# Router on centred rows, third shared tile behind the softmax's transposes, first scaling behind the first input

### What is the reference?

```python
x = x + 0.5 * ffn(layernorm(x))      # pass 0
x = x + attention(layernorm(x))      # recurrent attention, 16 heads of 128
x = x + 0.5 * ffn(layernorm(x))      # pass 1

def layernorm(x):
    return (x - mean(x)) / sqrt(var(x) + 1e-5)

def ffn(x):                          # F = 8 experts, E = 64 routes, TOPK = 6
    scores = softmax(x @ gate_weight.T)
    w_dense = top-6 of scores, zero elsewhere
    flat = w_dense[:, inv_mapping]                    # (T, 8, 8)
    scalar = flat.sum(-1)
    soft = softmax(where(flat == 0, -1e9, flat))
    for each expert f, with w = soft[:, f]:
        xe = x + w @ mask_up_W[f].T
        gate = silu(fused_linear(xe, gate weights, w))
        up = fused_linear(xe, up weights, w)
        y += scalar[:, f] * fused_linear(gate * up, down weights, w)
    shared = (silu(x @ sh_gate_W.T) * (x @ sh_up_W.T)) @ sh_down_W.T   # 352 wide inside
    return y + shared
```

### What was edited?

The rows less their mean (`xn_ffn`) are written first, turned by TensorE, copied by ScalarE to `centredT` (the place of the second expert input) and multiplied by the gate weights. The exponential takes the inverse root as its scale, and the row's maximum is multiplied by it. The normalised rows are written as before, to the place of the first expert input, and turned behind the logits. The third shared tile is issued behind the softmax's transposes, `scale_weights(0)` behind `add_w(0)`, the first shared tile's multiply ahead of `softT`. The counts of `warm` change: 10 to 6 at the start, 18 to 7 ahead of pass 1 (18 stay ahead of the attention), in the router 1 to 10 (pass 0) and 5 to 7 (pass 1).

```diff
-WARM_START, WARM_TURNS, WARM_ROUTER, WARM_KEYS = 10, 18, (1, 5), 18
+WARM_START, WARM_TURNS, WARM_ROUTER, WARM_KEYS = 6, (18, 7), (10, 7), 18
...
+        centredT = xe[1]
+        xn_routed = xe[0].rearrange("p k t -> p (k t)").rearrange("p (n d) -> p n d", n=CHUNKS)
... ScalarE
+            def centred(q):
+                for j, n in enumerate(PASS_CHUNKS[q]):
+                    act.wait_ge(S["ln_tr_c"], CHUNKS * q + j + 1)
+                    nc.scalar.copy(centredT[:, :, n * P:(n + 1) * P], pb[n][:, 0:W].rearrange("p (k t) -> p k t", k=KT)
+                                   ).then_inc(S["ln_ev_c"], 1)
             def ffn(q):
+                centred(q)
                 layernorm(2 * q)
...
                     nc.scalar.activation(lgt[:, n, 0:NE], pb[6][:, n * NE:(n + 1) * NE], ACT.Exp,
-                                         bias=mx[:, n:n + 1]).then_inc(S["rt_exp"], 1)
+                                         bias=mx[:, n:n + 1], scale=lnv[:, 3, n:n + 1]).then_inc(S["rt_exp"], 1)
... VectorE
                 link(last)
+                if k != 1:
+                    for n in chunks:
+                        V.tensor_scalar(xn_ffn[:, n, :], x_res[:, n, :], mv[:, n, 0:1], None,
+                                        ALU.subtract).then_inc(S["ln_xc"], 1)
                 V.tensor_scalar(lnv[:, 0, c], mv[:, c, 1], 1e-5, None, ALU.add).then_inc(S["ln_var"], 1)
...
-                V.reduce_max(mx[:, c], lg, AX.X, negate=True).then_inc(S["rt_shift"], 1)
+                link(V.reduce_max(mx[:, c], lg, AX.X, negate=True))
+                V.tensor_tensor(mx[:, c], mx[:, c], lnv[:, 3, c], ALU.mult).then_inc(S["rt_shift"], 1)
...
-                if q == 0:
-                    scale_weights(0)
+                shared_hidden(0)          # the multiply of one shared tile, as in the loop before
                 low = slice(2 * GR, 3 * GR)
                 for a in range(NE // GR):
                     dve.wait_ge(S["rt_soft_hi"], 2 * q + a + 1)
                     V.tensor_tensor(softT[a][low, cols], ...)
-                for m in range(SHT):
-                    (the multiply of shared tile m)
+                for m in range(1, SHT):
+                    shared_hidden(m)
...
                 add_w(0)
+                if q == 0:
+                    scale_weights(0)
                 weigh(0)
... TensorE
             def ffn(q):
-                layernorm(2 * q)
+                centred(q)                # waits for ln_xc, two transposes per chunk, waits for ln_ev_c
...
-                        last = MM(pb[6][:, n * NE:(n + 1) * NE], xnT[:, kt, n * P:(n + 1) * P], gwT[:, kt, :],
+                        last = MM(pb[6][:, n * NE:(n + 1) * NE], centredT[:, kt, n * P:(n + 1) * P], gwT[:, kt, :],
                                   start=kt == 0, stop=kt == KT - 1)
                 last.then_inc(S["rt_logits"], 1)
+                layernorm(2 * q)
...
-                shared(SHT - 1)
                 warm(WARM_ROUTER[q], 6)
                 for a in range(NE // GR):
                     ... the softmax's transposes
+                shared(SHT - 1)
...
-                    if i >= 1:
+                    if i == 0:
+                        pe.wait_ge(S["rt_softT"], 2 * q + NE // GR)
+                    else:
                         pe.wait_ge(S["we_ev"], g)
...
-                pe.wait_ge(S["rt_softT"], 2 * q + 1)
+                pe.wait_ge(S["rt_softT"], 3 * q + 1)
                 front(0)
...
-            warm(WARM_TURNS, BG[2])
+            warm(WARM_TURNS[0], BG[2])
...
-            warm(WARM_TURNS, DG[0])
+            warm(WARM_TURNS[1], DG[0])
```

More of the change, by code:

```diff
@@ L364, in macaron_kernel @@
             "pads_made",
-            "ln_stats", "ln_var", "power_made", "ln_rs", "ln_xn", "ln_tr", "ln_ev",
+            "ln_stats", "ln_xc", "ln_tr_c", "ln_ev_c", "ln_var", "power_made", "ln_rs", "ln_xn", "ln_tr", "ln_ev",
             "rt_logits", "rt_shift", "rt_exp", "rt_wd", "rt_wdt_tr", "rt_wdt", "rt_flat", "rt_mshift",
@@ L1053, in layernorm @@
                 chunks = PASS_CHUNKS[1] if k == 2 else PASS_CHUNKS[0]
-                xn = xn_attn if k == 1 else xn_ffn
+                xn = xn_attn if k == 1 else xn_routed
                 c = slice(chunks[0], chunks[-1] + 1)
@@ L1151, in ffn, with shared_hidden @@
                     last.then_inc(S["rt_soft"], 1)
-                if q == 0:
-                    scale_weights(0)
+                def shared_hidden(m):
+                    mw = min(P, ISH - m * P)
+                    dve.wait_ge(S["sh_silu"], SHT * q + m + 1)
+                    dve.wait_ge(S["sh_up"], SHT * q + m + 1)
+                    V.tensor_tensor(shh[m][0:mw, cols], shs[m][0:mw, cols], pb[2 * m + 1][0:mw, cols],
+                                    ALU.mult).then_inc(S["sh_h"], 1)
+                shared_hidden(0)
                 low = slice(2 * GR, 3 * GR)
@@ L1522, in layernorm, with centred @@
                 pe.wait_ge(S["ln_ev"], CHUNKS * k + len(chunks))
+            def centred(q):
+                for j, n in enumerate(PASS_CHUNKS[q]):
+                    pe.wait_ge(S["ln_xc"], CHUNKS * q + j + 1)
+                    for kt in range(KT):
+                        last = nc.tensor.transpose(pb[n][:, kt * P:(kt + 1) * P], xn_ffn[:, n, kt * P:(kt + 1) * P], ident[:, :])
+                    last.then_inc(S["ln_tr_c"], 1)
+                pe.wait_ge(S["ln_ev_c"], CHUNKS * q + len(PASS_CHUNKS[q]))
             def ffn(q):
-                layernorm(2 * q)
+                centred(q)
                 chunks, steps, at = PASS_CHUNKS[q], PASS_STEPS[q], FIRST_STEP[q]
```

### What did one profiled run look like?

One profiled execution on the slowest core, in us unless ns is written; L12 is line 12 of the kernel. 1 busy time (PEld: TensorE's weight loads), 2 busy tenths in 40 slices (PEclk: granted clock), 3 DMA queues, 4 the chain that ended last, 5 costly groups with the idle time before them and its releaser, 6 DMA issues.

```text
span 370.0 us, 6335 instructions; the slowest of 8 cores (366.0 to 370.0 us)
## 1 busy us (share of the span) xinstructions
PE 337.7 (91%) x2123; PEld 298.1 (81%) x2123; DVE 250.6 (68%) x683; ACT 180.0 (49%) x377; POOL 158.3 (43%) x291
## 2 busy tenths in 40 slices
PE   5958999999997998889989999999988999979996
PEld 5747888888875888768978789888788888969995
DVE  3645554543499898978799787998876563463643
ACT  1322122102299476866669667588742773243110
POOL 8602111100005776935948539766289555003000
PEclk9889999999999899999999999999999999999999
DMA  6999996300006000242100420000101199100000
GB/s 157 218 318 328 313 330 170 101 2 0 3 2 198 7 23 0 66 164 60 28 3 2 171 57 2 1 2 2 55 4 59 67 292 291 42 3 0 2 2 14
DMA packets 13679, 32.87 MB, mean 89 GB/s; under 512 B 3408, under 2 KB 7248, under 8 KB 12112
## 3 DMA queue, kind: packets, MB, share of 16 engines
q1 hardware_dynamic: 13648, 32.47, 29.6%
HBM read 32.34 MB, written 0.13 MB: 88 GB/s over the span
## 4 chain that ended last, share of the span: by engine, by line
PE 68%; DVE 11%; ACT 9%; DMA 4%; issue 4%; POOL 2%; SPq 1%; POOLq 0%; ACTq 0%; DVEq 0%
PE pb L1622 9%; PE pb L1711 8%; PE pb L1857 7%; PE pb L1742 6%; DMA arena<-expert_w 4%; PE pb L1624 4%; PE pb L1726 4%; PE pb L1648 3%; PE pb L1647 3%; PE pb L1609 3%; PE pb L1885 2%; DVE arena L1338 2%; DVE arena L1405 2%; PE pb L1862 2%; ACT arena L776 2%
## 5 line engine op out<-in xcount | busy, mean ns | idle before, releaser
L644 POOL TENSOR_TENSOR arena<-arena 128x256 f32<-128x256 f32 x56 | 40.1, 736 | 46.3 <-ACT arena L904 28.0
L1405 DVE SCALAR_TENSOR_TENSOR arena<-pb,arena 128x255 f32<-128x255 f32 (+2 forms) x144 | 50.7, 426 | 7.3 <-ACT arena L843 7.3
L1711 PE MATMUL pb<-arena 128*128 128x192 f32 x224 | 47.1, 336 | 1.2 <-POOL arena L623 1.2
L620 POOL TENSOR_TENSOR arena<-arena 128x256 f32<-128x256 f32 x56 | 39.0, 696 | 16.5 <-PE pb L1711 16.5
L1622 PE MATMUL pb<-arena 128*128 128x256 f32 (+1 forms) x192 | 39.5, 328 | 1.1 <-DVE arena L1122 1.1
L1857 PE MATMUL pb<-xnT,arena 128*128 128x256 f32 (+1 forms) x192 | 38.3, 345 | 0.6 <-ACT xnT L703 0.6
L1711 PEld LDWEIGHTS pb<-arena 128*128 128x128 f32 x224 | 36.3, 192 | 2.7 <-POOL arena L623 2.2
L1742 PE MATMUL pb<-arena 128*128 128x128 f32 x192 | 32.5, 288 | 5.9 <-ACT arena L776 5.7
L1742 PEld LDWEIGHTS pb<-arena 128*128 128x128 f32 x192 | 26.9, 190 | 12.6 <-ACT arena L776 10.3
L1857 PEld LDWEIGHTS pb<-xnT,arena 128*128 128x128 f32 x192 | 31.6, 190 | 3.6 <-ACT xnT L703 0.9
L1622 PEld LDWEIGHTS pb<-arena 128*128 128x128 f32 x192 | 30.9, 191 | 4.2 <-issue 1.5
(11 more groups left out here) (218 smaller groups left out, 733.5 us busy)
## 6 DMA issues: line engine op xcount, KB each, us to landing
arena<-expert_w SPq DMA_DIRECT2D x12, 1088.0 KB, 18.4
arena<-head_w SPq DMA_DIRECT2D x4, 1536.0 KB, 7.8
arena<-expert_scale SPq DMA_DIRECT2D x12, 320.0 KB, 14.8
arena<-gate_w SPq DMA_DIRECT2D x4, 514.0 KB, 3.8
arena<-out_w SPq DMA_DIRECT2D x4, 512.5 KB, 5.9
arena<-route_w SPq DMA_DIRECT2D x12, 144.0 KB, 13.3
arena<-head_w SPq DMA_DIRECT2D x4, 256.0 KB, 3.8
shw<-shared_gu SPq DMA_DIRECT2D x1, 704.0 KB, 7.7
```

Source lines behind the costliest of these rows:

```text
L620: nc.gpsimd.tensor_tensor(k2[:, :, 0:2 * nb], k2[:, :, 0:2 * nb], first.unsqueeze(3).broadcast_to([P, 2, 2 * nb, m]), ALU.mult).then_inc(S ...
L644: nc.gpsimd.tensor_tensor(r2, r2, by.unsqueeze(3).broadcast_to([P, QH, nb, m]), ALU.mult).then_inc(S["kr_scaled"], 1)
L1405: V.scalar_tensor_tensor(out=whole, in0=shifted_in, scalar=small[:, hp, h, 4 * z + i:4 * z + i + 1], in1=whole, op0=ALU.mult, op1=ALU.add) ...
L1711: last = MM(bank[:, hh].rearrange("p z (n m) -> p z n m", m=m), krp[l % 2][:, h, :], later, start=True, stop=True)
```

### How long did it take before?

| what | before |
|---|---|
| median of 3 runs | 370.52 us (370.42 to 371.05) |
| profiled execution: time, span of the slowest core | 371.91 us, 370.0 us |
| spans of the 8 cores | 366.0 to 370.0 us |
| busy: TensorE, VectorE, ScalarE, GpSimd | 91%, 68%, 49%, 43% |
| chain that ended last: TensorE, VectorE, ScalarE, DMA | 68%, 11%, 9%, 4% |
| granted TensorE clock, first 5 of 40 slices, in tenths | 9, 8, 8, 9, 9 |
| pass 0 until about 83 us, pass 1 from 319.5 us | |

### Faster or slower?

The kernel now needs 0.54% less time.

| | before | after |
|---|---|---|
| median of 10 runs each | 370.79 us | 369.23 us |
| ratio, 95% interval | | 0.9946 (0.9927 to 0.9965) |
| profiled execution: time, span of the slowest core | 371.91, 370.0 us | 369.20, 367.3 us |
| spans of the 8 cores | 366.0 to 370.0 us | 363.6 to 367.3 us |

The kernel is faster by 0.54%, 2.0 us of 370.8, where 4.3 us were forecast, and the time lies above the stated range of 364.6 to 368.6 us. Each column's ten runs hold one slow run (409.06 and 403.72 us), which the ratio leaves out. The medians themselves lie only 1.6 us apart: the ratio's interval, 1.3 to 2.7 us, covers both figures.

The account below looks back on a forecast made before the run. The prediction took later work as one TensorE chain, so 3.1 us from the first feed-forward pass and about 1.2 us from the second summed to 4.3 us: 370.5 to 366.2 us, between 364.6 and 368.6 us.

Parts of the forecast that it names:

- Pass 0: the transposes end at 19.74 us, TensorE waits 3.64 us, and filling that hole gives 1.7 us, the clock another 1.7 us.: First feed-forward pass, ahead of the first expert product: third shared tile and later scaling gain 3.4 us at full effect.
- Pass 0: the router loses 0.3 us.: First pass's router: VectorE's queue and TensorE's shared tile leave little gain; 0.3 us of loss allowed, leaving 3.1 us.
- Pass 1: about 1.2 us.: Second pass's router: logits almost 2 us earlier, but exponential and shared tiles still wait, so about 1.2 us remains.
- the way to a slower kernel: Second pass: fewer warm-ups and short holes drop the clock, costing 5 to 6 us, 371.5 us; slower given 0.04.
- All later work is one chain, so the terms add.: Behind both passes' gains: all later work is one TensorE chain, so the sum is 4.3 us.

### Why was the prediction wrong?

The kernel went from 370.79 to 369.23 us in the medians, ratio 0.9946, or 2.0 us by the ratio. The main cause is the router's earlier start: with the centred router alone and TensorE kept busy the kernel took 368.31 us (ratio 0.9945), with the reordering alone 370.17 us (ratio 0.9985). A part of that gain was lost again to TensorE's lower clock in pass 1. Averaged over the cores of the profiled executions the end comes 1.9 us earlier: 0.8 us by the router of pass 0, 0.45 us by one core that waited for late weights before and on which no such wait shows after, 0.1 us by the new order in pass 0, and 0.5 us in pass 1. On the four cores that kept the upper clock pass 1 fell from 48.84 to 47.55 us; on the other four it stayed near 49.0 us. The slowest core sets the time, and in the profiled execution it was one of the latter. With warm-up products in the three holes ahead of pass 1 all eight cores took 47.55 us, and the kernel 368.19 us (ratio 0.9936).

- *Pass 0: the transposes end at 19.74 us, TensorE waits 3.64 us, and filling that hole gives 1.7 us, the clock another 1.7 us.* **This is the step that failed**, and the largest error. The rows were those of the slowest core, whose first expert's weights landed late. On the seven other cores the wait was 1.72 us, the first down projection behind it took 1.56 and not 2.80 us, and the stretch from the transposes to the first gate product took 7.06 us. After the change it takes 6.95 us. The reordering alone was measured at 370.17 us (ratio 0.9985), 0.11 us better in pass 0 on a normal core, as the third shared tile's 1.89 us take the place of the wait and the down projection then waits 0.22 us for that tile's multiply. The 3.4 us were about true of one core in eight: there the stretch fell by 3.7 us, from 10.67 us to the 6.95 us of all cores. Averaged over the cores the term was worth 0.57 us. Even that execution could gain only a part of it, since the next slowest core stood 1.6 us behind (spans of 370.0 and 368.4 us). The Trainium skill describes what hit that one core ("TensorE: Matmul & The Clock Gate", section "HAM oscillation — how this bites in real kernels"): a wait for a DMA between two bursts of products lets the clock go back, and the next burst starts low. The trace agrees for that core, where TensorE waited 3.64 us for VectorE and VectorE for the DMA: 2.80 us for six passes that take 1.56 us elsewhere.
- *Pass 0: the router loses 0.3 us.* The sign was wrong. The logits started at 6.90 to 7.13 instead of 9.66 to 9.94 us, and the softmax's transposes at 18.78 instead of 19.57 us on average. How much of this is the router's can't be said to better than some tenths: a second execution with the same code up to there gave 19.31 us, and one with the router of before 19.91 us. What held back more is the first shared tile, on which the transpose of the top-6 weights waits in TensorE's order. It ran at about half speed, 3.30 to 3.78 us for eight passes on seven of eight cores, as it had before (3.02 to 3.73 us). With one more warm-up product in each of three waits at the start (and the holes ahead of pass 1 filled) it took 1.97 to 2.58 us, the transposes started at 17.88 us and the kernel took 366.26 us (ratio 0.9883); of the 1.9 us that this is below 368.19 us, 0.55 us are a shorter attention, which these products do not explain.
- *Pass 1: about 1.2 us.* The mechanism and the size were right where the clock stayed up: 1.29 us, of which 1.16 us are the router's and 0.13 us the new order's. The holes around the two transposes were named in the prediction, but only as the way to a slower kernel, at 5 to 6 us, and not as a part of the likeliest case. They cost 1.4 to 1.6 us on half of the cores. This term was worth 0.54 us on average, and a loss of 0.3 us (48.84 to 49.14 us) on the core that set the profiled time. The Trainium skill ("TensorE: Matmul & The Clock Gate", section "A second HAM failure mode: psum-queue depth-cycling") speaks of many short idle times between groups of products that make the clock go back and forth. The trace agrees for pass 1 in that short holes alone are enough: three of 0.46 to 0.60 us, none of them near the 3.64 us of the late core, and a clock of 0.50 to 0.55 behind them on four cores, while the other four kept 1.00 behind the same holes.
- *All later work is one chain, so the terms add.* In the profiled executions nothing behind takes a gain back: the attention took 222.99 us before and 222.98 us after, the rest of pass 0 the same within 0.03 us. But two parts of a change do not add where they share the clock. The centred router alone gave 370.77 us (ratio 0.9995, no gain to be seen), the reordering alone 0.15%, both together 0.54%. With the router alone the hole between the softmax's transposes and the first expert product (1.72 us in pass 0, 1.31 us in pass 1) stays, and the new ones come ahead of it. Five cores then lost the clock in pass 0 (8.36 to 8.55 us instead of 7.06 us), and pass 1 took 49.1 to 49.4 us on all eight. With that hole and those ahead of pass 1 filled by warm-up products the router alone took 368.31 us (ratio 0.9945). So the reordering is worth about 0.24 us by its order (0.11 us in pass 0, 0.13 us in pass 1) and the rest as work that fills a hole.

Open: why four cores of eight lost the clock in pass 1 and four did not, with equal holes; why the wait of 1.72 us costs the clock on five cores with the router alone and on none of the seven before; how often a core's first weights come late; and why the attention took 222.1 to 222.6 us on average with the centred router alone, with the same kept busy, and with all holes filled, and 222.9 to 223.0 us in the other executions. Late weights were traced twice, on one core of eight before (VectorE waited 1.83 us) and on one with the router alone kept busy (0.80 us), both with the scaling ahead of the first expert product. The times fit: 5 of the 37 runs of the kernel before lie 1.1 to 1.9 us above its median, and none of the 28 runs of the kernels with the scaling behind the first input does. That these runs had late weights is not shown.

### What carries over to other kernels?

Before a wait that was read on the slowest core is counted as a gain, look up the same rows on the other cores: a program on eight cores gains what its normal cores gain, plus a part of what the odd one loses. A change that starts TensorE's work earlier by cutting it into short pieces should be costed with its clock on each core, and the waits between the pieces filled with products that end as the data come. Two parts of a change that each open or fill a hole must be timed together, as neither shows its worth alone.

### What did the runs show of the hardware?

- Holes far shorter than a microsecond mattered where they followed each other: behind holes of 0.59 or 0.60, 0.52 and 0.46 us ahead of pass 1 the granted clock was 0.50 to 0.55 of full from 321 to 324 us on four cores of eight, and with the same stretch filled all eight cores took the short time.
- The same wait of 1.72 us ahead of the first expert product cost nothing beyond itself on seven cores before, and 1.3 to 1.5 us on five of eight with the centred router alone. So the length of a wait does not give its price. Nor did the rows just ahead of it: two cores of one execution showed the same rows over the 4 us before the wait, and the six passes behind it took 2.86 us on one and 1.56 us on the other.
- At the start the granted clock in the records can't be trusted: from 10 to 14 us it reads 1.00 on core 3 after the change, where the first shared tile's eight passes took 3.78 us. They took 1.99 us on core 7 of the same execution. The durations of equal passes tell the level there.
